# Transformer blocks on one core: the first key and query stack in halves, queries loaded by SyncE in two lots, the quantizer's maximum without GpSimd

## The chip, the cores and the metric

The kernel runs on one core of one Trainium2 chip. A core has TensorE (PE: matmuls, and PEld: its weight loads), VectorE (DVE), ScalarE (ACT), GpSimd (POOL) and SyncE (SP), which work through their own programs in order and wait for each other by semaphores, and 16 DMA engines that all queues share. Time is device microseconds of a whole execution; several executions are timed and their median counts. A profile is taken of one execution more.

## The reference

Two pre-norm transformer blocks on x of 4 batches x 512 tokens x 128 features, 16 heads of 8. Cut to what matters:

```python
# layer 0: latent attention (causal), then an int4-quantized linear layer with a low-rank term
c_kv = xn @ W_dkv.T
q_lat = einsum(q, k_eff)                       # q = xn @ W_dq.T @ W_uq.T
attn = softmax(where(causal, q_lat @ c_kv.T / sqrt(8), -inf))
x = x + (attn @ c_kv) @ v_eff                  # per head
scale = max(abs(kernel)) / 7; w = clip(round(kernel / scale), -8, 7) * scale
x = x + layernorm(x) @ w + bias + (layernorm(x) @ a) @ b
# layer 1: attention with circulant projections (not causal), then a spiking feed-forward
Q, K, V = circulant(xn, wq_c) + wq_b, circulant(xn, wk_c) + wk_b, circulant(xn, wv_c) + wv_b
x = x + circulant(softmax(Q K.T / sqrt(8)) @ V, wo_c) + wo_b
y = square(relu(layernorm(x) @ W_fc.T)) @ W_proj.T
x = x + mean over 5 steps of spikes of a leaky integrate-and-fire neuron driven by y
```

## The kernel before, in words

The program is written engine by engine, with the order of all work computed ahead. **A phase** is the attention of one batch in one layer; there are eight, in the order of PHASES: layer 0 of batches 0, 1, 2, layer 1 of batch 0, layer 0 of batch 3, layer 1 of batches 1, 2, 3. A phase has 16 **slots**: four groups of four heads, times four blocks of 128 keys. In a slot TensorE makes four E tiles or fewer (scores with keys on partitions, line 751), ACT takes their exponentials (line 1117), and TensorE multiplies the exponentials by the values (line 833). Six slots ahead (LEAD) TensorE makes the same scores with queries on partitions, the M units (line 769), and VectorE takes their row maxima (line 920). Both are masked by line 788 in layer 0. When a group's maxima are complete, in a group's slot 2 for the next group, VectorE splits them, TensorE turns them (line 809), ACT copies them out (line 1126), and SyncE sends them by two DMAs of 4 KB into two extra rows of the query stack (`load_max_rows`, line 438). The next group's first E tile waits for these.

Scores are taken in bf16 from **stacks**: q and k are each split into three bf16 parts, high, middle and low, and six products of parts lie under each other in `q_stack` and `k_stack`, 48 rows for each half of the partitions. So a stack is written by 12 DMAs for q and 12 for k, 64 KB each: six with the high part, four with the middle, two with the low one. There are two stacks of each; the phases take turns. The parts come about as follows: TensorE multiplies the normalised, turned x by the weights (line 681), ACT writes the high part and a full copy (lines 1152, 1153), GpSimd subtracts and splits the rest (`split`, lines 545 to 551). For the very first stack VectorE splits k and SyncE loads q (`load_first_q`); every later stack is loaded by GpSimd alone (`load`, line 525), q before k, right after the last E tile that reads what the stack held before.

All else are **side steps**: the table SIDE_AT gives each a place in slots (13.5 is the middle of slot 13), for all engines alike, and `order_of(s)` sorts the work of a slot. Chain "q" is layer 0's normalisation and projections of a batch; "m" adds the attention to x (line 573, GpSimd), normalises, applies the linear layer and makes layer 1's projections; "e" is the end of a batch; "w" prepares weights. GpSimd's normalisations are four operations each (line 516). START is what comes before the first M unit. Among the weights the int4 scale needs the largest absolute value of a matrix: VectorE reduces each row (line 1075), GpSimd reduces over partitions (line 603), `int4_weight` does the rest. GpSimd also loads the circulant vectors, biases and feed-forward weights (lines 617 to 626 and 600).

Each engine takes its program strictly in order, so a wait holds everything behind it. Score tiles go through four PSUM banks that ACT reads and three that VectorE reads.

## Time and profile before

| | us |
|---|---|
| median of 3 timed executions | 522.21 |
| lowest and highest | 521.07, 523.5 |
| profiled execution | 527.24 |
| its span, first to last instruction | 525.4 |
| busy: TensorE | 418.6 |
| busy: VectorE | 357.1 |
| busy: ACT | 291.9 |
| busy: GpSimd | 268.9 |

The mean granted clock of TensorE was 0.886 of full speed. Busy times overlap, so they don't add up to the span; what ends the wait of the engine that everything else waits for has to be read from the chain of waits and the engines' rows. In the rows of an engine in order of time the columns are the start and the length in us, engine and line, operation, what it writes and reads, the count of merged instructions, and in brackets the engine's idle time before and what ended it.

### The profile page before, as it was taken

How to read it: one execution, taken by the hardware profiler on the slowest of the kernel's cores; microseconds unless marked ns; L12 is line 12 of the kernel's file. 1: busy time of each engine (PE TensorE's matmuls, PEld its weight loads, DVE VectorE, ACT ScalarE, POOL GpSimd, SP SyncE). 2: the span in 40 equal slices, each digit the busy share in tenths (PEclk: the TensorE clock that was granted, in tenths of full speed). 3: DMA queues.
4: the chain of work that ended last, by engine and by line, in shares of the span. 5: the costliest groups of instructions: out<-in, count | busy, mean ns of one | idle time of the engine just before them, and what ended most of it. 6: DMA issues, size and time to landing. Idle time of an engine off the chain costs nothing.

```text
span 525.4 us, 9614 instructions
## 1 busy us (share of the span) xinstructions
PE 418.6 (80%) x3621; PEld 175.4 (33%) x3621; DVE 357.1 (68%) x775; ACT 291.9 (56%) x610; POOL 268.9 (51%) x387
## 2 busy tenths in 40 slices
PE   4407979979996889799958988779989879888582
PEld 2203434545452433123524423122222312232241
DVE  3407567657775689796755588698887698955225
ACT  2200645756663467578647346576858666778220
POOL 6940595594479548702983249542791130306005
PEclk9755888988998799899998869798999999999865
DMA  3490143081018002900540004500180000000000
GB/s 89 67 108 19 51 92 43 2 113 32 2 37 108 2 2 47 96 2 2 84 41 2 2 1 84 59 2 2 28 95 1 2 2 21 2 1 2 20 1 20
DMA packets 18966, 18.23 MB, mean 35 GB/s; under 512 B 8376, under 2 KB 15752, under 8 KB 18920
## 3 DMA queue, kind: packets, MB, share of 16 engines
q0 software_dynamic: 9440, 13.04, 18.4%
q1 hardware_dynamic: 9480, 4.57, 4.4%
q8 instruction: 29, 0.48, 0.4%
q14 instruction: 17, 0.14, 0.1%
HBM read 3.59 MB, written 1.05 MB: 9 GB/s over the span
## 4 chain that ended last, share of the span: by engine, by line
PE 45%; DVE 18%; POOL 13%; DMA 9%; ACT 8%; issue 4%; SPq 1%; POOLq 0%; DVEq 0%; ACTq 0%
DVE row_max L920 13%; PE heads_bank L833 12%; PE bank_dve L769 8%; DMA q_stack<-max_rows 6%; PE bank_act L751 5%; ACT probs L1117 4%; PE bank_act L681 4%; POOL k_stack L525 4%; PE bank_act L717 3%; POOL q_stack L525 3%; DMA k_stack<-parts_k 2%; PE bank_act L703 2%; PE bank_act L648 2%; PE bank_dve L816 2%; PE bank_dve L653 2%
## 5 line engine op out<-in xcount | busy, mean ns | idle before, releaser
L920 DVE TENSOR_REDUCE row_max<-bank_dve 128x1 f32<-128x512 f32 (+2 forms) x448 | 268.8, 647 | 106.3 <-PE bank_dve L788 71.9
L1117 ACT ACTIVATE probs<-bank_act 128x512 f32<-128x512 f32 (+1 forms) x448 | 225.2, 575 | 116.3 <-PE bank_act L788 65.7
L769 PE MATMUL bank_dve<-k_stack,q_stack 48*128 48x512 bf16 (+3 forms) x512 | 160.1, 368 | 39.4 <-DVE row_max L920 18.6
L751 PE MATMUL bank_act<-q_stack,k_stack 50*128 50x512 bf16 (+3 forms) x512 | 140.5, 363 | 20.9 <-DMA q_stack<-max_rows 19.5
L833 PE MATMUL heads_bank<-probs,v_ones 128*18 128x512 f32 (+3 forms) x1024 | 122.9, 552 | 0.2 <-ACT probs L1117 0.2
L769 PEld LDWEIGHTS bank_dve<-k_stack,q_stack 48*128 48x128 bf16 x512 | 44.9, 97 | 178.0 <-DVE row_max L920 129.4
L788 PE MATMUL bank_act<-mask_kq,pick 64*128 64x128 bf16 (+1 forms) x512 | 55.2, 216 | 0.0
L788 PE MATMUL bank_dve<-mask_qk,pick 64*128 64x64 bf16 (+1 forms) x512 | 54.5, 218 | 0.0
L525 POOL DMA_DIRECT2D k_stack<-parts_k x96 | 53.5, 565 | 0.6 <-POOL parts_q L551 0.3
L751 PEld LDWEIGHTS bank_act<-q_stack,k_stack 50*128 50x128 bf16 x512 | 38.8, 97 | 40.8 <-DMA q_stack<-max_rows 21.3
L545 POOL TENSOR_TENSOR rest<-full_q,parts_q 128x512 f32<-128x512 f32 x8 | 9.2, 1154 | 79.0 <-ACT full_q L1157 44.5
L525 POOL DMA_DIRECT2D q_stack<-parts_q x84 | 47.6, 574 | 2.5 <-POOL parts_k L551 2.2
L788 PEld LDWEIGHTS bank_act<-mask_kq,pick 64*128 64x128 bf16 x512 | 42.0, 101 | 9.1 <-issue 4.0
L788 PEld LDWEIGHTS bank_dve<-mask_qk,pick 64*128 64x128 bf16 x512 | 40.3, 102 | 6.4 <-issue 2.4
L591 POOL TENSOR_SCALAR spikes<-drive 128x512 bf16<-128x512 f32 x4 | 6.8, 1700 | 60.0 <-ACT drive L1108 60.0
L594 POOL TENSOR_SCALAR spikes<-membrane 128x512 bf16<-128x512 f32 x15 | 23.9, 1601 | 14.3 <-DVE membrane L1033 14.1
L833 PEld LDWEIGHTS heads_bank<-probs,v_ones 128*18 128x18 f32 x1024 | 18.0, 98 | 28.9 <-ACT probs L1117 11.3
L1126 ACT COPY max_rows<-bank_act 32x128 bf16<-32x128 bf16 x32 | 8.1, 252 | 34.0 <-PE bank_act L809 33.9
L516 POOL TENSOR_SCALAR normed_m<-x,mean_var_m,rstd_m 128x128 f32<-128x128 f32 x32 | 25.0, 794 | 0.8
L717 PE MATMUL bank_act<-hidden,proj_t 128*128 128x256 f32 x64 | 16.7, 407 | 3.3 <-ACT hidden L1174 3.0
L703 PE MATMUL bank_act<-normed_t_e,fc_t 128*128 128x512 f32 x28 | 18.3, 740 | 0.8 <-ACT normed_t_e L1108 0.8
L505 POOL TENSOR_SCALAR var_eps_m<-mean_var_m 128x4 f32<-128x4 f32 x8 | 1.6, 197 | 33.8 <-DVE mean_var_m L952 33.8
(182 smaller groups left out, 435.2 us busy)
## 6 DMA issues: line engine op xcount, KB each, us to landing
k_stack<-parts_k POOLq DMA_DIRECT2D x96, 64.0 KB, 4.6
q_stack<-parts_q POOLq DMA_DIRECT2D x84, 64.0 KB, 3.6
x_normed<-in_L_attn_x_dram SPq DMA_DIRECT2D x4, 256.0 KB, 2.8
x_added<-in_L_attn_x_dram SPq DMA_DIRECT2D x4, 256.0 KB, 3.5
q_stack<-max_rows SPq DMA_DIRECT2D x64, 4.0 KB
out_dram<-result SPq DMA_DIRECT2D x4, 256.0 KB, 2.3
q_stack<-parts_q SPq DMA_DIRECT2D x12, 64.0 KB
v_bias<-in_L_attn_wv_b_dram POOLq DMA_DIRECT2D x4, 64.0 KB, 9.6
```

The lines of the kernel that those rows point to most:

```text
L516: last = pool.tensor_scalar(normed[k][:, b, :], x[:, b, :], mean_var[k][:, b, 0:1], rstd[k][:, b:b + 1], ALU.subtract, ALU.mult)
L525: pool.dma_start(stack[first:first + HEAD_DIM, :, :], parts[t][HALF * half:HALF * half + HALF, part, :]).then_inc(loaded, 16)
L594: pool.tensor_scalar(spikes[:, k - 1, :], membranes[k % 2][:], -THRESHOLD, None, ALU.is_lt).then_inc(spike_ready, 1)
L681: pe.matmul(bank[:], w[:], normed_t["q" if l == 0 else "m2"][:], start=True, stop=True).then_inc(act_full, 1)
L703: pe.matmul(bank[:], fc_t[:, f * P:(f + 1) * P], normed_t["e"][:], start=True, stop=True).then_inc(act_full if use in ACT_AT else dve_full, 1)
L717: last = pe.matmul(bank[:, 0:TOKENS // 2], proj_t[:, f, :], hidden[:, f, cols], start=(f == 0), stop=(f == CHUNKS - 1))
L751: return pe.matmul(bank_of(("E", slot, t))[:, k * width:(k + 1) * width], k_stack[n][lo:lo + ROWS, pair, kb * P:(kb + 1) * P], q_stack[n][ ...
L769: return pe.matmul(bank_of(("M", slot, u))[:, k * width:(k + 1) * width], q_stack[n][lo:lo + MAX_ROW, pair, qb * P:(qb + 1) * P], k_stack[ ...
L788: return pe.matmul(bank_of(fill)[:, begin:begin + width], weights, moving, start=False, stop=narrow)
L833: last = pe.matmul(heads_bank[32 * j:32 * j + V_COLS, first:TOKENS], v_ones[n][:, kb * COUPLES + g2, gp, j, :], probs[slot % P_RING][:, be ...
L920: dve.tensor_reduce(to, scores, AX_X, ALU.max).then_inc(dve_read, 1)
L1117: act.activation(probs[slot % P_RING][:, begin:begin + len(js) * width], act_bank(use)[:, 0:len(js) * width], ACT.Exp).then_inc(act_read, 1)
```

## The change

*First stack in halves.* The first stack's 24 loads become 48 of half the size: first those of head pairs 0 to 3, then those of pairs 4 to 7. M units of slot 0 wait for the first half alone, those of slot 8 for the second. For this the first batch's projection weights exist once more in an order in which a half lies together (`first_w`, `put_first`). SyncE loads the halves of q, GpSimd those of k.

*First two batches' parts.* ACT writes the high part and signals it by itself (`first_high`), VectorE subtracts from the PSUM bank, ACT casts the middle part, VectorE makes the low one. The second batch's q and k move from slots 0 and 1 into START, and START turns the first x ahead of `weights_3`. Parts have two buffers. GpSimd computes the first inverse deviation ahead of the masks; VectorE's memsets of `v_ones` come first.

*Later stacks.* GpSimd loads k at the start of a phase. SyncE loads q, behind the max rows of a phase's slot 2 (high part) and of its slot 6 (middle and low); the second stack's q stays on GpSimd.

*Weights.* SyncE takes over the circulant vectors, biases and feed-forward weights, in slots 2, 6, 10 and 14 of the first phase or behind the first stack. The largest absolute value goes by a transpose, a reduction on VectorE, and a product with a row of ones; `int4` comes 5 slots sooner.

*GpSimd's normalisation* is two operations on all four blocks.

Cut to its core:

```diff
-    ("w", 0): {"absmax": 0.2, "hankel": 4.8, "int4": 7.9, "low_rank": 10.9, "circulants": 12.9, "bias_order": 12.9,
+    ("w", 0): {"absmax_row": 0.2, "absmax_all": 1.2, "int4": 2.9, "low_rank": 10.9, "circulants": 12.9, "bias_order": 12.9,
                "bias_columns": 16.9, "fc_turned": 28.5, "proj_turned": 30.2},
-    ("q", 1): {"q": 0.5, "k": 1.5, "v": 2.9},
+    ("q", 1): {"v": 2.9},
...
-                       for _t, _part, _after in (("q", 0, 0.1), ("q", 1, 0.6), ("q", 2, 1.1),
-                                                 ("k", 0, 1.6), ("k", 1, 2.2), ("k", 2, 2.7))}
+                       for _t, _part, _after in (("q", 0, 2.6), ("q", 1, 6.6), ("q", 2, 6.7),
+                                                 ("k", 0, 0.1), ("k", 1, 0.9), ("k", 2, 1.6))}
+SIDE_AT[LOADS[1]] |= {"load_q0": 0.8, "load_q1": 0.85, "load_q2": 0.87}
...
-START = [("q", "norm", 0), ("w", "weights_turned", 0), ("w", "weights_1", 0), ("w", "weights_2", 0),
-         ("w", "weights_3", 0), ("q", "scale", 0), ("q", "norm", 1), ("q", "turn", 0), ("q", "q", 0), ("q", "k", 0),
-         ("q", "v", 0), ("q", "scale", 1), ("q", "turn", 1)]
+START = [("q", "norm", 0), ("w", "weights_turned", 0), ("w", "weights_1", 0), ("q", "scale", 0), ("w", "weights_2", 0),
+         ("q", "turn", 0), ("w", "weights_3", 0), ("q", "norm", 1), ("q", "scale", 1), ("q", "q", 0), ("q", "k", 0),
+         ("q", "v", 0), ("q", "turn", 1), ("q", "q", 1), ("q", "k", 1)]
...
+        def first_rows(t, h, part):
+
+            for term, half in loads_of(t, part):
+                to, first = HALF * half + term * HEAD_DIM, HALF * half + HALF // 2 * h
+                yield ((q_stack if t == "q" else k_stack)[0][to:to + HEAD_DIM, PAIR_HALF * h:PAIR_HALF * (h + 1), :],
+                       parts[(t, 0)][first:first + HALF // 2, part, :])
...
-            def load_first_q(part):
-                if part == 0:
+            def load_first_q(h, part):
+                if h == 0 and part == 0:
+                    sp.wait_ge(first_high["q"], 1)
+                elif h == 0 and part == 1:
                     sp.wait_ge(act_read, ACT_AT[("q", "q", 0)] + 1)
-                else:
-                    sp.wait_ge((middle_ready, low_ready)[part - 1][(0, "q")], 1)
-                for term, half in loads_of("q", part):
-                    first = HALF * half + term * HEAD_DIM
-                    sp.dma_start(q_stack[0][first:first + HEAD_DIM, :, :], parts["q"][HALF * half:HALF * half + HALF, part, :]
-                                 ).then_inc(first_q_loaded, 16)
+                elif h == 0:
+                    sp.wait_ge(low_ready[(0, "q")], 1)
+                for dst, src in first_rows("q", h, part):
+                    sp.dma_start(dst, src).then_inc(first_loaded[("q", h)], 16)
...
+            def load_q(chain, part, run):
+                number, n = LOADS.index((chain, run)), LOADS.index((chain, run)) % 2
+                l = 0 if chain == "q" else 1
+                if part == 0:
+                    sp.wait_ge(act_full, last_tile((number - 1) * PHASE_SLOTS - 1) + 1)
+                    sp.wait_ge(act_read, ACT_AT[(chain, "q", run)] + 1)
+                elif part == 1:
+                    sp.wait_ge(middle_ready[(l, "q")], run - 1 if chain == "q" else run + 1)
+                else:
+                    sp.wait_ge(low_ready[(l, "q")], run + 1)
+                for term, half in loads_of("q", part):
+                    first = HALF * half + term * HEAD_DIM
+                    sp.dma_start(q_stack[n][first:first + HEAD_DIM, :, :],
+                                 parts[("q", n)][HALF * half:HALF * half + HALF, part, :]).then_inc(q_loaded[n], 16)
+            def load_late(slot):
+                def spread(dst, src):
+                    sp.dma_start(dst, src.rearrange("(o n) -> o n", o=1).to_broadcast([P, P])).then_inc(late_loaded, 16)
+                if slot == 2:
+                    spread(linear_bias[:], ffn_bias)
+                    spread(out_bias[:], wo_b)
...
+            for h in range(2):
+                for part in range(3):
+                    load_first_q(h, part)
+            for w, c in enumerate((wq_c, wk_c, wv_c, wo_c)):
+                twice = circ_ap[w:w + 1, :].rearrange("o (r n) -> o r n", r=2)
+                for r in range(2):
+                    sp.dma_start(twice[:, r, :], c.rearrange("(o n) -> o n", o=1)).then_inc(doubled, 16)
+            for k, b in enumerate((wq_b, wk_b)):
+                sp.dma_start(bias_rows[:, k, :], b.rearrange("(o n) -> o n", o=1)).then_inc(hankel_loaded, 16)
             load_max_rows(0)
+            sp.wait_ge(doubled, 16 * 8)
+            for w in range(4):
+                window = bass.AP(tensor=circ_ap.tensor, offset=w * 2 * P, ap=[[1, P], [1, P]])
+                sp.dma_start(hankel[:, w, :], window).then_inc(hankel_loaded, 16)
 
             for s in range(SLOTS):
                 if s in X_ADDED_STEPS:
...
                 for kind, what in order:
                     if kind == "max":
                         load_max_rows(what)
+                    elif kind == "side" and what[1].startswith("load_q") and LOADS.index((what[0], what[2])) > 1:
+                        load_q(what[0], int(what[1][-1]), what[2])
+                load_late(s)
...
+            inverse_std("q", 0)
...
-                for b in range(BLOCKS):
-                    last = pool.tensor_scalar(normed[k][:, b, :], x[:, b, :], mean_var[k][:, b, 0:1], rstd[k][:, b:b + 1],
-                                              ALU.subtract, ALU.mult)
-                last.then_inc(normed_ready[k], 1)
+                means = mean_var[k][:, :, 0:1].to_broadcast([P, BLOCKS, P])
+                scales = rstd[k][:].rearrange("p (b o) -> p b o", o=1).to_broadcast([P, BLOCKS, P])
+                pool.tensor_tensor(normed[k][:], x[:], means, ALU.subtract).then_inc(centred, 1)
+                runs_centred[0] += 1
+                pool.wait_ge(centred, runs_centred[0])
+                pool.tensor_tensor(normed[k][:], normed[k][:], scales, ALU.mult).then_inc(normed_ready[k], 1)
...
             def load_stack(chain, t, part, run):
                 number = LOADS.index((chain, run))
-                if number > 1 and t == "q" and part == 0:
+                if number > 1 and t == "q":
+
+                    return
+                if number == 1:
+                    if part == 0:
+                        pool.wait_ge(first_high[t], 2)
+                    elif part == 1:
+                        pool.wait_ge(act_read, ACT_AT[("q", t, 1)] + 1)
+                    else:
+                        pool.wait_ge(low_ready[(0, t)], 2)
+                elif t == "k" and part == 0:
                     pool.wait_ge(act_full, last_tile((number - 1) * PHASE_SLOTS - 1) + 1)
                 load(t, number, part)
...
+            def load_first_k(h, part):
+                if h == 0 and part == 0:
+                    pool.wait_ge(first_high["k"], 1)
+                elif h == 0 and part == 1:
+                    pool.wait_ge(act_read, ACT_AT[("q", "k", 0)] + 1)
+                elif h == 0:
+                    pool.wait_ge(low_ready[(0, "k")], 1)
+                for dst, src in first_rows("k", h, part):
+                    pool.dma_start(dst, src).then_inc(first_loaded[("k", h)], 16)
+
+            inverse_std("q", 1)
+            for h in range(2):
+                for part in range(3):
+                    load_first_k(h, part)
...
-                if slot % PHASE_SLOTS == 0 and u == 0 and k == 0:
-                    if slot == 0:
-                        pe.wait_ge(first_q_loaded, STACK_DONE)
+                if slot in (0, PHASE_SLOTS // 2) and u == 0 and k == 0:
+                    for t in "qk":
+                        pe.wait_ge(first_loaded[(t, slot // (PHASE_SLOTS // 2))], STACK_DONE)
+                elif slot % PHASE_SLOTS == 0 and u == 0 and k == 0:
+                    number = slot // PHASE_SLOTS
+                    pe.wait_ge(k_loaded[n], (number + 1) // 2 * STACK_DONE)
+                    if number == 1:
+                        pe.wait_ge(second_q_loaded, STACK_DONE)
                     else:
-                        pe.wait_ge(q_loaded[n], (slot // PHASE_SLOTS + 1) // 2 * STACK_DONE)
-                    pe.wait_ge(k_loaded[n], (slot // (2 * PHASE_SLOTS) + 1) * STACK_DONE)
+                        pe.wait_ge(q_loaded[n], number // 2 * STACK_DONE)
...
+                elif name == "absmax_row":
+                    pe.wait_ge(absmax_ready, 1)
+                    last = pe.transpose(bank[0:1, 0:P], absmax[:], ident[:])
+                elif name == "absmax_all":
+                    pe.wait_ge(minus_made, 2)
+                    pe.wait_ge(dve_read, DVE_AT[("w", "absmax_row", 0)] + 1)
+                    last = pe.matmul(bank[:, 0:1], ones_row[:], peak[:], start=True, stop=True)
...
+                elif (chain, step) == ("w", "absmax_row"):
+                    dve.wait_ge(dve_full, DVE_AT[("w", "absmax_row", 0)] + 1)
+                    dve.tensor_reduce(peak[:], dve_bank(("w", "absmax_row", 0))[0:1, 0:P], AX_X, ALU.max).then_inc(dve_read, 1)
...
+            side("q", "norm", 0)
+            side("q", "scale", 0)
+            side("q", "norm", 1)
+            dve.memset(heads_bank[:], 0.0).then_inc(heads_free, 1)
+            dve.wait_ge(act_full, ACT_AT[("q", "turn", 0)] + 1)
+            side("q", "scale", 1)
+            for n in range(2):
+                for t in "qk":
+                    dve.wait_ge(first_high[t], n + 1)
+                    dve.tensor_tensor(first_rest[t][:], act_bank(("q", t, n))[:], parts[(t, n)][:, 0, :], ALU.subtract
+                                      ).then_inc(rest_ready[(0, t)], 1)
+                    dve.wait_ge(act_read, ACT_AT[("q", t, n)] + 1)
+                    dve.tensor_tensor(parts[(t, n)][:, 2, :], first_rest[t][:], parts[(t, n)][:, 1, :], ALU.subtract
+                                      ).then_inc(low_ready[(0, t)], 1)
+            dve.wait_ge(w_loaded[2], 16 * 4)
+            dve.tensor_reduce(absmax[:], raw_int4[:], AX_X, ALU.max, apply_absolute_value=True).then_inc(absmax_ready, 1)
...
+                    if number < 2:
+                        act.copy(split_parts[:, 0, :], bank[:]).then_inc(first_high[step], 1)
+                        act.wait_ge(rest_ready[(0, step)], number + 1)
+                        act.copy(split_parts[:, 1, :], first_rest[step][:]).then_inc(act_read, 1)
```

What stands on SyncE around the third stack (in the phase that begins with slot 16), before:

```order
L438 DMA q_stack<-max_rows 2x8x128 [waits act_read]
L438 DMA q_stack<-max_rows 2x8x128
L399 DMA x_added<-in_L_attn_x_dram 128x4x128 [waits x1_ready]
L438 DMA q_stack<-max_rows 2x8x128 [waits act_read]
L438 DMA q_stack<-max_rows 2x8x128
```

and of after:

```order
L457 DMA q_stack<-max_rows 2x8x128 [waits act_read]
L457 DMA q_stack<-max_rows 2x8x128
L472 DMA q_stack<-parts_q 8x8x512 [waits act_read,act_full]
L472 DMA q_stack<-parts_q 8x8x512 x5
L418 DMA x_added<-in_L_attn_x_dram 128x4x128 [waits x1_ready]
L457 DMA q_stack<-max_rows 2x8x128 [waits act_read]
L457 DMA q_stack<-max_rows 2x8x128
L472 DMA q_stack<-parts_q 8x8x512 [waits middle_ready_q0]
L472 DMA q_stack<-parts_q 8x8x512 x3
L472 DMA q_stack<-parts_q 8x8x512 [waits low_ready_q0]
L472 DMA q_stack<-parts_q 8x8x512
```

The first lot of queries now stands behind the max rows of slot 2 and ahead of the wait for x1, the second behind the max rows of slot 6.

GpSimd at the same turn (the split of k, the loads, then x of chain "m"), before:

```order
L545 TENSOR_TENSOR rest<-full_k,parts_k 128x512 [waits act_read,low_ready_q0]
L548 TENSOR_SCALAR parts_k<-rest 128x512 [waits rest_ready_k0]
L551 TENSOR_TENSOR parts_k<-rest,parts_k 128x512 [waits middle_ready_k0]
L525 DMA q_stack<-parts_q 8x8x512 [waits act_full,low_ready_k0]
L525 DMA q_stack<-parts_q 8x8x512 x11
L525 DMA k_stack<-parts_k 8x8x512 x12
L573 TENSOR_TENSOR x<-x_added,heads 128x512 [waits x_added_loaded,dve_read]
```

and of after:

```order
L620 TENSOR_TENSOR rest<-full_k,parts_k 128x512 [waits act_read,low_ready_q0]
L623 TENSOR_SCALAR parts_k<-rest 128x512 [waits rest_ready_k0]
L626 TENSOR_TENSOR parts_k<-rest,parts_k 128x512 [waits middle_ready_k0]
L593 DMA k_stack<-parts_k 8x8x512 [waits act_full,low_ready_k0]
L593 DMA k_stack<-parts_k 8x8x512 x11
L649 TENSOR_TENSOR x<-x_added,heads 128x512 [waits late_loaded,x_added_loaded,dve_read]
```

Twelve loads are gone from between the split and the addition of x.

GpSimd at the beginning, from the second inverse deviation to the second stack, before:

```order
L617 DMA circ_twice<-in_L_attn_wo_c_dram 16x8 x2
L545 TENSOR_TENSOR rest<-full_q,parts_q 128x512 [waits act_read]
L548 TENSOR_SCALAR parts_q<-rest 128x512 [waits rest_ready_q0]
L551 TENSOR_TENSOR parts_q<-rest,parts_q 128x512 [waits middle_ready_q0]
L525 DMA k_stack<-parts_k 8x8x512 [waits act_read,low_ready_q0]
L525 DMA k_stack<-parts_k 8x8x512 x5
L525 DMA k_stack<-parts_k 8x8x512 [waits middle_ready_k0]
L525 DMA k_stack<-parts_k 8x8x512 x3
L525 DMA k_stack<-parts_k 8x8x512 [waits low_ready_k0]
L525 DMA k_stack<-parts_k 8x8x512
```

and of after:

```order
L559 TENSOR_TENSOR rstd_q<-var_eps_q,minus_half 128x4 [waits eps_added_q]
L687 DMA k_stack<-parts_k 8x4x512 [waits first_high_k]
L687 DMA k_stack<-parts_k 8x4x512 x5
L687 DMA k_stack<-parts_k 8x4x512 [waits act_read]
L687 DMA k_stack<-parts_k 8x4x512 x3
L687 DMA k_stack<-parts_k 8x4x512 [waits low_ready_k0]
L687 DMA k_stack<-parts_k 8x4x512 x13
L593 DMA q_stack<-parts_q 8x8x512 [waits first_high_q]
L593 DMA q_stack<-parts_q 8x8x512 x5
L593 DMA q_stack<-parts_q 8x8x512 [waits act_read]
```

The split has left GpSimd, the keys come in 24 half loads, and the second stack's loads follow right behind.

## Rows read from the trace of the kernel before

**Rows 1.** The page's busy times, shares of the span and instructions of each engine.

```profile
PE 418.6 (80%) x3621; PEld 175.4 (33%) x3621; DVE 357.1 (68%) x775; ACT 291.9 (56%) x610; POOL 268.9 (51%) x387
```

**Rows 2.** The page's chain of waits that ended last, by engine.

```profile
PE 45%; DVE 18%; POOL 13%; DMA 9%; ACT 8%; issue 4%; SPq 1%; POOLq 0%; DVEq 0%; ACTq 0%
```

**Rows 3.** The chain of waits to 75 us: start, length, what.

```profile
12.98 2.06 PE bank_act L681 x2
...
26.35 12.41 DMA k_stack<-parts_k
...
38.90 0.29 PE bank_dve L769 x2
...
50.84 1.81 DMA q_stack<-max_rows
...
54.26 2.02 PE bank_act L681 x2
...
57.93 1.12 PE bank_act L681 x2
```

**Rows 4.** SyncE in order of time, 0 to 62 us.

```profile
16.16 7.91 SPq L425 DMA_DIRECT2D q_stack<-parts_q  x12
```

**Rows 5.** GpSimd in order of time, 0 to 40 us.

```profile
16.22 1.15 POOL L545 TENSOR_TENSOR rest<-full_q,parts_q 128x512 f32<-128x512 f32 x1 [0.24 <-ACT full_q L1153]
...
20.03 6.88 POOL L525 DMA_DIRECT2D k_stack<-parts_k  x12 [0.30 <-POOL parts_q L551]
...
31.91 0.56 POOL L626 DMA_DIRECT2D raw_proj<-in_L_ffn_W_proj_dram  x1
```

**Rows 6.** A stretch: busy time by engine, granted clock, DMA share, GB/s.

```profile
28.00:30.00 2.00, 0.00 (x0) 0.00 (x0) 0.00 (x0) 0.00 (x0) 2.00 (x4) 0.50 1.06 96
```

**Rows 7.** Two turns: GpSimd, ACT's max rows, the chain's landing.

```profile
104.15 6.84 POOL L525 DMA_DIRECT2D q_stack<-parts_q  x12 [0.30 <-POOL parts_k L551]
110.98 6.66 POOL L525 DMA_DIRECT2D k_stack<-parts_k  x12
...
152.66 6.78 POOL L525 DMA_DIRECT2D q_stack<-parts_q  x12 [0.30 <-POOL parts_k L551]
...
156.20 0.25 ACT L1126 COPY max_rows<-bank_act 32x128 bf16<-32x128 bf16 x1 [0.50 <-PE bank_act L809]
...
110.93 4.60 DMA q_stack<-max_rows
```

**Rows 8.** TensorE's waits for max rows: whole span, 38 to 110, 450 to 526 us.

```profile
PE bank_act L751 <- DMA q_stack<-max_rows: 19.5, 10, 2.8
...
PE bank_act L751 <- DMA q_stack<-max_rows: 4.5, 3, 2.5
...
PE bank_act L751 <- DMA q_stack<-max_rows: 1.1, 1, 1.1
```

**Rows 9.** TensorE in order of time, at four stops.

```profile
115.57 0.61 PE L751 MATMUL bank_act<-q_stack,k_stack 50*128 50x512 bf16 x2 [2.31 <-DMA q_stack<-max_rows]
...
161.77 0.39 PE L751 MATMUL bank_act<-q_stack,k_stack 50*128 50x512 bf16 x2 [2.31 <-DMA q_stack<-max_rows]
...
169.45 0.23 PE L769 MATMUL bank_dve<-k_stack,q_stack 48*128 48x128 bf16 x1 [2.13 <-DVE row_max L920]
...
274.91 0.63 PE L648 MATMUL bank_act<-ident,normed_m 128*128 128x128 f32 x4 [2.69 <-POOL normed_m L516]
```

**Rows 10.** The page's loads of keys (us to landing) and two GpSimd groups.

```profile
k_stack<-parts_k POOLq DMA_DIRECT2D x96, 64.0 KB, 4.6
...
L545 POOL TENSOR_TENSOR rest<-full_q,parts_q 128x512 f32<-128x512 f32 x8 | 9.2, 1154 | 79.0 <-ACT full_q L1157 44.5
...
L516 POOL TENSOR_SCALAR normed_m<-x,mean_var_m,rstd_m 128x128 f32<-128x128 f32 x32 | 25.0, 794 | 0.8
```

**Rows 11.** Two stretches behind a stop: busy times, clock, DMA share, GB/s.

```profile
114.00:118.00 4.00, 2.43 (x26) 1.04 (x28) 0.69 (x1) 1.57 (x3) 3.98 (x8) 0.65 1.12 109
118.00:122.00 4.00, 4.00 (x42) 1.65 (x37) 2.69 (x11) 1.88 (x5) 3.45 (x5) 0.50 0.70 105
```

162 lines of the change are left out of this document (78 added, 84 removed).

## The prediction

> **What bounds the kernel now.** I read the page first, then the chain of waits, then each engine in order of time. TensorE is busy for 80% of the span [rows 1] and leads the chain with 45%, VectorE follows with 18%, GpSimd with 13% and DMA with 9% [rows 2]: TensorE comes nearest to setting the pace, so the question is where it stands still. Two places answer it.
>
> The **beginning**. TensorE's first score is at 38.90 us, and the chain shows what it waited for: the last keys of the first stack, whose transfer took 12.41 us from 26.35 on [rows 3]. SyncE issues the queries from 16.16 us [rows 4]; GpSimd issues no key before 20.03, because it first splits the queries (from 16.22), and right behind the keys it sends weights that nobody needs yet, to 32 us [rows 5]. From 28 to 30 us the DMA engines are full (share 1.06) at 96 GB/s [rows 6]: the late keys stood in a queue.
>
> The **turns of the phases**. GpSimd issues a stack's 24 loads in one go, 13.5 us (104.15 to 117.64). Among them SyncE sends the row maxima that the next group's first exponentials need: 8 KB, which landed after 4.60 us [rows 7], where with the queues nearly idle it was 1.81 [rows 3]. TensorE stood for such rows 10 times, 19.5 us in all [rows 8]. Four further stops come of GpSimd being late with its other work behind the loads: 7.8 us together, the first 2.13 us (VectorE stood for x, added on GpSimd after its loads, and TensorE for VectorE), the last 2.69 [rows 9].
>
> **Part by part.** The sum is made against the profiled execution, 527.24 us (span 525.4 and 1.8 around it); the median of the runs shown is 522.21, 5.0 less, and I take the same difference off both.
>
> *First parts.* Before, ACT wrote high part and full copy, then the split followed. Now the high part alone releases loads, and VectorE subtracts straight from PSUM, so GpSimd splits nothing here. TensorE turns x ahead of weights_3, which brings the first query product about one microsecond forward from 12.98 [rows 3]. The memsets that VectorE now makes ahead of its statistics are covered by TensorE's weight products, which the turn stands behind in any case. So I put the high queries at 14.6 us (SyncE's loads began at 16.16) and the high keys at 16.8, instead of 20.03.
>
> *Halves.* The first scores need 12 half loads each of queries and keys. GpSimd's twelve issues took 6.88 us [rows 5], so the last key of the first half leaves near 23.6 instead of 26.35. No row shows a half load. It lands at best after the 4.6 us median of key loads [rows 10], at worst after the 12.41 of the full queue. Half the bytes are in front now, and 0.9 MB of spread and feed-forward weights are gone from behind, so I take the near end: 28 us instead of 38.76, **10.8 us** won (2.8 to 10.8, and 12 if a half load issues or lands faster than a whole one).
>
> *What is then late.* From the first score to the first max rows' way there are 11.9 us of the same work (38.90 to 50.84 [rows 3]), so they set out near 40. By then GpSimd is still issuing: 24 half loads and the second stack's 24 whole ones, 48 x 0.57 = 27 us, to about 44. So these rows pay a turn's 4.60 us and not 1.81: **2.8 us back**. On SyncE they also stand behind 24 half loads (16 us at the 7.91 us for twelve [rows 4]) and ten small ones; SyncE is free near 36, so this costs nothing unless those drag by 4 us. The first exponentials start near 45.
>
> *The second batch's q and k.* Their products, 2.02 and 1.12 us on the chain among the first tiles [rows 3], move into the wait for the stack: **3.1 us** (0 if the first scores, which queue behind them on TensorE, are held up; they should end near 24). Before 110 us TensorE stood for max rows three times, 4.5 us [rows 8]; the two stops that fall among the second stack's loads lose their cause, since it is in by 47: **3.0 us** (2 to 3.9).
>
> *Absolute maximum.* A transpose, a one-column product and two small VectorE operations stand among the first tiles in place of the GpSimd reduction, which delayed nobody. **0.5 us lost** (0 to 1).
>
> *Turns.* GpSimd issues 12 key loads instead of 24: 6.7 us less. SyncE takes the queries, six after the max rows of a phase's slot 2, six after those of slot 6. Before, the max rows were copied 3.5 us after the first load in the earliest case (156.20 against 152.66 [rows 7]) and 6 to 8 us after it in the other five; now the last key load is issued by about then, and only its bytes are ahead. The stops at the six turns sum to 13.9 us (19.5 less 4.5 before 110 us and 1.1 at the very end [rows 8]), 2.3 each. A landing halfway between 1.81 and 4.60 takes 1.4 us off each, one that is free takes off all; with most rows leaving behind the keys I count **10 us** (0 to 13.9). The four stops behind GpSimd are each shorter than the 6.7 us that it wins, and a normalisation becomes two operations like L545's 1.15 us for four of 0.79 [rows 10], 0.9 us less: **6 us** of the 7.8 (3 to 7.8).
>
> *Clock.* After such a stop TensorE's granted clock falls: 0.65 in the mean of 114 to 118 us and 0.50, that is 1.2 GHz, to 122 [rows 11]. Two products that take 0.39 us at 161.77 take 0.61 at 115.57 [rows 9]. Eight stops with some 4 us of this behind each would give back 9 us were TensorE alone the bound there; VectorE often is beside it, so I take **4 us** (0 to 9).
>
> Sum: 10.8 - 2.8 + 3.1 + 3.0 - 0.5 + 10 + 6 + 4 = 33.6 us. 527.2 becomes 494, and 522.2 becomes **489**.
>
> **A rule that speaks against it.** The max rows are slow exactly while other queues run [rows 7]. The Trainium skill's page "DMA: Bandwidth & Descriptors", section "Issuing engines are not separate DMA queues", says that transfers started by different engines run on the same 16 DMA engines and interleave, and that starting them from several saves issue time alone. The share above 1.0 [rows 11] agrees with that. By this rule moving the queries to SyncE would shorten no landing; the result is the first rival's, while the sum above rests on the queries' later place.
>
> **Rivals.**
> 1. *The stops stay.* The keys alone keep the DMA engines busy when the max rows leave, and SyncE's six query loads come right on top of them. For it: the share rises to 1.12 while GpSimd issues at an even pace [rows 11], so there is a queue behind the last issue. Against: half the bytes have moved behind the max rows. Then 13 of the 14 us of turns and clock are lost: 502. Chance 0.17.
> 2. *The first half is held up by the second.* SyncE and GpSimd together issue 64 KB of half loads in some 0.6 us, about 105 GB/s, more than the full engines moved [rows 6]. If the second half's queries, from 22 us on, push the first half's keys back by 6 us, the time is 495. Chance 0.13.
> 3. *The queries come too late, and it is slower.* The second lot leaves after the max rows of slot 6, and the next phase's first maxima are in slot 10. A slot is 2.9 us (16 of them from 115.57 to 161.77 [rows 9]), so there are 10 us, less some 4 for six issues: a landing of over 6 us stops TensorE, which takes all in order, with exponentials, sums and maxima queued behind, and VectorE and ACT with it. SyncE's wait for x1 at the start of slot 6 can push the lot too. With the 12.41 us of the full queue [rows 3] it would be 6 us at each of six turns, 36 us, and the 14 us of turns and clock not won: 489 + 50 = 539. It is slower than before from a landing of about 10 us on. In the median whole loads took 4.6 us [rows 10], hence chance 0.04.
> 4. *No change*: what the stops lose comes back as VectorE's time, second in the chain [rows 2], and the beginning is DMA's. 521. Chance 0.03.
>
> **How the numbers follow.** The forecast, 489, has 0.63. Its own ends: with all upper bounds 46 us are won, 476; with turns and clock as forecast and the rest at its lower bounds 18, 504. The range 475 to 507 takes in rivals 1 and 2; some 0.15 is left out, on both sides. A measurement of this kernel can't tell a change within 0.5% (2.6 us) from none. Faster by more: 0.93 (forecast, rivals 1 and 2). Within: 0.03. Slower: 0.04.
>
> **What would show it.** The first score near 28 us and the first exponentials near 45, with the first max rows landing in 4 to 5 us. At the turns a load run of 6.7 us on GpSimd, max rows landing in about 3 us, TensorE's wait for them under 6 us in all instead of 19.5, x added some 6 us sooner after the loads begin, and no stretch of 0.50 like that to 122 us. Wrong would be: a wait of TensorE for queries in slot 10 of a phase; a first score later than 33 us; the max rows' wait where it was; or row maxima as the releaser of stops as long as the ones that went.

## The result, and the profile after

The changed kernel takes **505.47 us** (median of 4 executions, 502.92 to 507.96) where the kernel before takes 522.86 on the same chip (4 executions, 521.07 to 529.52): a ratio of **0.968, interval 0.961 to 0.975**. Forecast were 489 us in a range of 475 to 507. The direction is right and the time lies in the range, but 17.4 us were won where the working came to 33.6. The profiled execution took 505.88 us, 21.4 less than the profiled one before.

Three lines of the page: span, TensorE's busy time, shares of the chain by engine (before: [rows 1, 2]).

```profile
span 504.1 us, 9627 instructions
PE 416.2 (83%) x3624; PEld 175.3 (35%) x3624; DVE 362.0 (72%) x782; ACT 292.5 (58%) x614; POOL 199.4 (40%) x269
PE 51%; DVE 27%; ACT 7%; DMA 4%; POOL 4%; issue 3%; SPq 1%; POOLq 0%; DVEq 0%; ACTq 0%
```

TensorE's busy time is 2.4 us less, so what was won is waiting: GpSimd fell from 13% of the chain to 4%, DMA from 9% to 4%.

The beginning in the chain of waits of the kernel after (start, length, what):

```profile
16.66 6.15 POOL k_stack L687 x11
22.81 5.14 DMA k_stack<-parts_k
28.09 0.29 PE bank_dve L841 x2
...
40.08 8.00 DMA q_stack<-max_rows
48.32 0.61 PE bank_act L819 x2
```

Against [rows 3]: the first score is at 28.09 us instead of 38.90. But the first group's max rows, 8 KB, take 8.00 us to land where they took 1.81, and the first exponentials' score is at 48.32 instead of 52.90. Of 10.8 us won, 4.6 are left. What the queues did meanwhile, SyncE and GpSimd in order of time:

```profile
14.52 17.23 SPq L445 DMA_DIRECT2D q_stack<-parts_q  x24
...
39.32 1.42 SPq L457 DMA_DIRECT2D q_stack<-max_rows  x2
45.20 1.78 SPq L504 DMA_DIRECT2D hankel<-circ_twice  x4
...
29.77 6.67 POOL L593 DMA_DIRECT2D q_stack<-parts_q  x12
36.43 6.65 POOL L593 DMA_DIRECT2D k_stack<-parts_k  x12
```

GpSimd sent the second stack's 24 loads from 29.77 to 43.08 us, so most of them stood ahead of the max rows, which left at 40.08, and the rest came beside them. From 38 to 48 us the DMA view has (queue: packets, MB, share of 16 engines):

```profile
q0 software_dynamic: 663, 0.86, 82.0%
q1 hardware_dynamic: 380, 0.13, 8.9%
```

GpSimd's queue holds 82% of the engines, SyncE's, with the max rows in it, 9%.

The turns, TensorE's stops in order of time with the releaser in brackets, and the sum of its waits for max rows (us, times, longest):

```profile
147.86 0.61 PE L819 MATMUL bank_act<-q_stack,k_stack 50*128 50x512 bf16 x2 [2.10 <-DMA q_stack<-max_rows]
248.59 0.63 PE L713 MATMUL bank_act<-ident,normed_e 128*128 128x128 f32 x4 [0.92 <-POOL normed_e L586]
252.20 1.08 PE L713 MATMUL bank_act<-ident,normed_m 128*128 128x128 f32 x4 [0.64 <-POOL normed_m L586]
...
PE bank_act L819 <- DMA q_stack<-max_rows: 10.3, 4, 6.9
```

Where the waits for max rows were 19.5 us in 10 stops [rows 8], 3.4 us are left beside the first group's 6.9; the stops behind GpSimd [rows 9] have shrunk to 0.9 and 0.6 us.

Unforeseen is the end. Every engine closes its program with an instruction called DRAIN. The line that closes the program (L257 after, L252 before), by engine: durations in ns as least, median, greatest; then the time of start. The first three are of after, the last three of before.

```profile
L257 POOLq DRAIN  x1: 11810/11810/11810, 492.0 to 492.0; - x1
L257 SPq DRAIN  x1: 13/13/13, 499.0 to 499.0; - x1
L257 SPq EVENT_SEMAPHORE  x1: 17/17/17, 504.0 to 504.0; - x1
...
L252 POOLq DRAIN  x1: 6902/6902/6902, 518.3 to 518.3; - x1
L252 SPq DRAIN  x1: 7/7/7, 524.6 to 524.6; - x1
L252 SPq EVENT_SEMAPHORE  x1: 17/17/17, 525.4 to 525.4; - x1
```

SyncE, the last to work, is done at 499.0 us, yet the program closes at 504.0: GpSimd's closing DRAIN ran from 492.0 to 503.8. Before, it lasted 6.9 us instead of 11.8 and ended 0.6 us behind SyncE.

The two executions can be laid side by side at the points where ACT copies a group's max rows (L1126 before, L1216 after; group numbers count from 0). The rows of groups 5, 28 and 31, before first:

```profile
110.00 0.25 ACT L1126 COPY max_rows<-bank_act 32x128 bf16<-32x128 bf16 x1 [0.50 <-PE bank_act L809]
430.96 0.25 ACT L1126 COPY max_rows<-bank_act 32x128 bf16<-32x128 bf16 x1 [0.43 <-PE bank_act L809]
477.00 0.25 ACT L1126 COPY max_rows<-bank_act 32x128 bf16<-32x128 bf16 x1
...
100.72 0.25 ACT L1216 COPY max_rows<-bank_act 32x128 bf16<-32x128 bf16 x1 [1.49 <-PE bank_act L881]
403.08 0.25 ACT L1216 COPY max_rows<-bank_act 32x128 bf16<-32x128 bf16 x1
450.77 0.25 ACT L1216 COPY max_rows<-bank_act 32x128 bf16<-32x128 bf16 x1
```

Starts in us:

| place | before | after | won so far |
|---|---|---|---|
| first score | 38.90 | 28.09 | 10.8 |
| first exponentials' score | 52.90 | 48.32 | 4.6 |
| max rows of group 5 | 110.00 | 100.72 | 9.3 |
| max rows of group 28 | 430.96 | 403.08 | 27.9 |
| max rows of group 31 | 477.00 | 450.77 | 26.2 |
| end of the program | 525.4 | 504.1 | 21.3 |

So the turns (group 5 to 28) gave 18.6 us between these two executions, close to the forecast 20; the beginning and the end fell short.

### The profile page after: what moved, and what is told of

Same layout as the page of the kernel before. It is cut to its first block, busy times and chain, and to the rows that moved or that the text cites. A ratio compares the mean times of both kernels' runs of the same rounds, so it can differ in the third digit from the quotient of the medians.

```text
span 504.1 us, 9627 instructions
## 1 busy us (share of the span) xinstructions
PE 416.2 (83%) x3624; PEld 175.3 (35%) x3624; DVE 362.0 (72%) x782; ACT 292.5 (58%) x614; POOL 199.4 (40%) x269
## 4 chain that ended last, share of the span: by engine, by line
PE 51%; DVE 27%; ACT 7%; DMA 4%; POOL 4%; issue 3%; SPq 1%; POOLq 0%; DVEq 0%; ACTq 0%
DVE row_max L1000 19%; PE heads_bank L905 14%; PE bank_dve L841 10%; PE bank_act L819 5%; ACT probs L1207 4%; PE bank_act L749 3%; PE bank_act L785 3%; DMA q_stack<-max_rows 3%; PE bank_dve L718 3%; PE bank_dve L860 2%; PE bank_act L713 2%; PE bank_act L771 2%; PE bank_dve L888 2%; POOL k_stack L687 1%; PE bank_act L860 1%
## 5 line engine op out<-in xcount | busy, mean ns | idle before, releaser
L819 PE MATMUL bank_act<-q_stack,k_stack 50*128 50x512 bf16 (+3 forms) x512 | 137.8, 357 | 11.7 <-DMA q_stack<-max_rows 10.3
L905 PE MATMUL heads_bank<-probs,v_ones 128*18 128x512 f32 (+3 forms) x1024 | 121.4, 545 | 0.2 <-ACT probs L1207 0.2
L860 PE MATMUL bank_act<-mask_kq,pick 64*128 64x128 bf16 (+1 forms) x512 | 54.1, 211 | 0.0
L819 PEld LDWEIGHTS bank_act<-q_stack,k_stack 50*128 50x128 bf16 x512 | 38.0, 95 | 30.5 <-issue 10.8
L593 POOL DMA_DIRECT2D k_stack<-parts_k x84 | 47.1, 568 | 1.9 <-POOL parts_k L626 1.9
L860 PEld LDWEIGHTS bank_act<-mask_kq,pick 64*128 64x128 bf16 x512 | 40.8, 99 | 8.2 <-issue 2.7
L620 POOL TENSOR_TENSOR rest<-full_q,parts_q 128x512 f32<-128x512 f32 x6 | 6.9, 1155 | 67.7 <-ACT full_q L1255 49.9
L905 PEld LDWEIGHTS heads_bank<-probs,v_ones 128*18 128x18 f32 x1024 | 18.0, 97 | 26.2 <-issue 10.0
L1216 ACT COPY max_rows<-bank_act 32x128 bf16<-32x128 bf16 x32 | 8.1, 252 | 25.9 <-PE bank_act L881 25.9
L687 POOL DMA_DIRECT2D k_stack<-parts_k x24 | 13.1, 555 | 4.9 <-ACT parts_k L1246 4.9
```

The source lines that it names most:

```text
L593: pool.dma_start(stack[first:first + HEAD_DIM, :, :], parts[(t, n)][HALF * half:HALF * half + HALF, part, :]).then_inc(loaded, 16)
L687: pool.dma_start(dst, src).then_inc(first_loaded[("k", h)], 16)
L819: return pe.matmul(bank_of(("E", slot, t))[:, k * width:(k + 1) * width], k_stack[n][lo:lo + ROWS, pair, kb * P:(kb + 1) * P], q_stack[n][ ...
L860: return pe.matmul(bank_of(fill)[:, begin:begin + width], weights, moving, start=False, stop=narrow)
L905: last = pe.matmul(heads_bank[32 * j:32 * j + V_COLS, first:TOKENS], v_ones[n][:, kb * COUPLES + g2, gp, j, :], probs[slot % P_RING][:, be ...
```

## The experiments

All are edits of the changed kernel; ratios are to the kernel before, timed on the same chip. The changed kernel itself, run again twice, gave 508.23 us (0.966, 0.959 to 0.972) and 506.31 (0.965, 0.960 to 0.971), with the same closing DRAIN of 11.81 us and first landings of 7.27 and 7.68 us.

### Who holds the first max rows up

My theory was that their small packets wait behind something: the ten small loads that SyncE issues ahead of them, or GpSimd's second stack. First the small loads behind:

```diff
+            load_max_rows(0)
             for w, c in enumerate((wq_c, wk_c, wv_c, wo_c)):
...
-            load_max_rows(0)
```

> The ten small loads (circulant vectors twice, two biases) go behind the first max rows on SyncE instead of ahead of them. Theory A: the max rows wait in SyncE's own queue behind these small transfers, each of which waits for a packet of GpSimd's second stack: landing 8.0 falls to 4.5 to 5 us, the first score for the exponentials comes at about 45 instead of 48.3, the time is 3 us less. Theory B: only GpSimd's second-stack loads delay them: landing stays at 7 to 8 us, the time does not change.

Measured: 503.74 us, ratio 0.959 (0.952 to 0.966). The landing is still 6.42 us. That is some 1 us shorter, but in the runs below that leave the loads of the beginning alone it lies anywhere from 6.8 to 9.0 us, so little or nothing of it need be the small loads' doing. The median's gain over the changed kernel is within the intervals. Then the second stack's first load waits until the rows have landed:

```diff
+                    if t == "q" and part == 0:
+                        pool.wait_ge(max_loaded[0], 32)
                     if part == 0:
                         pool.wait_ge(first_high[t], 2)
```

> GpSimd starts the second stack's 24 loads only when the first max rows have landed; the small loads stay ahead of them. A and B both: landing about 2 us, the first score for the exponentials at about 42.3, 6 us earlier. What is given back: the second stack's loads now run from 42 to 56 us, under the second group's max rows (set out near 52), which then land in 4 to 5 us instead of under 2 and stop TensorE by 1 to 2.5 us as in the kernel before. Net 3 to 5 us less than the changed kernel. If the time does not fall at all, the first stop was not on the path.

Measured: 502.54 us, ratio 0.954 (0.948 to 0.959). Its chain of waits, and TensorE's stop at the second group:

```profile
40.23 1.82 DMA q_stack<-max_rows
51.74 5.98 DMA q_stack<-max_rows
...
57.77 0.61 PE L821 MATMUL bank_act<-q_stack,k_stack 50*128 50x512 bf16 x2 [3.19 <-DMA q_stack<-max_rows]
```

The landing is 1.82 us, as in [rows 3], with the small loads still ahead on SyncE: the second stack was the cause. But its loads then met the second group's rows, which took 5.98 us. Both edits together:

> Both edits. Theory A and B: landing of the first max rows 1.8 us, as with idle queues; the small loads then run with the second stack's. As the second edit alone within 1 us (3 to 5 us less than the changed kernel), since with GpSimd's loads out of the way the small ones cost little; if the small loads matter without GpSimd's traffic too, 1 us better than that.

Measured: 509.67 us, ratio 0.967 (0.961 to 0.973). This expectation fell. Its chain:

```profile
45.39 4.94 DMA circ_twice<-in_L_attn_wo_c_dram
...
54.42 7.87 DMA q_stack<-max_rows
```

Now the small loads go while GpSimd's run, and SyncE, which waits for them before `hankel`, holds the second group's rows behind that wait. At last the second stack in two steps, q behind the first group's rows, k behind the second's:

```diff
                     if part == 0:
+                        pool.wait_ge(max_loaded["qk".index(t)], 32)
                         pool.wait_ge(first_high[t], 2)
```

> The changed kernel, with GpSimd's loads of the second stack held: q until the first group's max rows have landed, k until the second group's have. Theory (the 8.0 us landing is the wait of small packets behind GpSimd's 4 KB packets): the first landing is 1.8 us as with the wait for q alone (there 1.82 and then 5.98 for the second group), the second is under 3 us, the stop at the second group's exponentials falls from 3.2 us to under 1 us, and the run is 2 to 4 us under the one with q's wait alone: ratio 0.946 to 0.951. Rival (what is saved at the second group is taken back by VectorE, which has the row maxima of the groups after it to make, or by k's loads meeting the third group's rows): ratio 0.952 to 0.957, no better than with q's wait alone.

Measured: 501.23 us, ratio 0.952 (0.945 to 0.959). The first landing is 1.79 us, the first exponentials' score stands at 42.20 instead of 48.32, and no wait for max rows in the run is over 2.0 us (4.0 in all, 4 times). In the profile group 5 is copied at 95.45 us, where the kernel with q's wait alone has 99.41 and the changed kernel 100.72. The landings came as the theory said; the ratio, 0.952 against 0.954 with q's wait alone, is at the rival's end and within the intervals.

### What the halves are worth

The first scores wait for both halves:

```diff
-                        pe.wait_ge(first_loaded[(t, slot // (PHASE_SLOTS // 2))], STACK_DONE)
+                        for h in range(2):
+                            pe.wait_ge(first_loaded[(t, h)], STACK_DONE)
```

> The changed kernel, but the first scores wait for both halves of the first stack. If the halves won what the first score shows (10.8 us, forecast as such), the first score comes near 36 us instead of 28.1 and the run ends 7 to 8 us later, ratio near 0.981. Rival: the max rows of the first group are what the halves only hand the time to; copied near 47 us they then set out when GpSimd's queue has emptied, land in 1.8 to 3 us instead of 7 to 8, and the first exponentials' score comes near 50 us instead of 48; then the run ends only 1 to 3 us later than the changed kernel, ratio 0.967 to 0.971.

Measured: 511.58 us, ratio 0.972 (0.965 to 0.979). TensorE's first score and its first exponentials, and the landing in the chain:

```profile
38.55 0.29 PE L842 MATMUL bank_dve<-k_stack,q_stack 48*128 48x128 bf16 x2 [17.27 <-DMA q_stack<-parts_q]
...
50.53 1.80 DMA q_stack<-max_rows
52.59 0.61 PE L819 MATMUL bank_act<-q_stack,k_stack 50*128 50x512 bf16 x2 [0.67 <-DMA q_stack<-max_rows]
```

The rival's mechanism holds: the halves bring the first score forward by 10.5 us (38.55 to 28.09), and the landing takes 6.2 of that back (8.00 against 1.80). The first exponentials lose 4.3 us, and at group 31 the copies are 2.7 us apart from the second repeat of the changed kernel (454.64 and 451.93). The ratio, 0.972, is just above the rival's 0.971 and well under 0.981.

### What the turns are worth, by place and by engine

The later queries back on GpSimd, at their old places ahead of the keys:

```diff
-                       for _t, _part, _after in (("q", 0, 2.6), ("q", 1, 6.6), ("q", 2, 6.7),
-                                                 ("k", 0, 0.1), ("k", 1, 0.9), ("k", 2, 1.6))}
+                       for _t, _part, _after in (("q", 0, 0.1), ("q", 1, 0.6), ("q", 2, 1.1),
+                                                 ("k", 0, 1.6), ("k", 1, 2.2), ("k", 2, 2.7))}
...
-                    elif kind == "side" and what[1].startswith("load_q") and LOADS.index((what[0], what[2])) > 1:
-                        load_q(what[0], int(what[1][-1]), what[2])
...
```

> The changed kernel with the later queries back on GpSimd, at their old places ahead of the keys; the first stack, the parts, the weights and the normalisation stay as changed. Theory (the turns gave 18.7 us of the difference, from max-row copy 6 to copy 28): the gain between those copies goes, so the time is 16 to 20 us above the changed kernel's, a ratio of 0.99 to 1.005; the rows of TensorE show 2 to 2.5 us of wait for the max rows at the turns again, in 5 or 6 places. Rival (the gain in the middle came from GpSimd's lighter normalisation and from the weights, the queries' place counts little): under 8 us above the changed kernel, a ratio under 0.985. For the end: GpSimd's closing DRAIN took 11.8 us in every run with the new program and 6.9 us in the kernel before; if its length follows the number of loads that GpSimd issues (120 in the changed kernel, 204 here and 180 of the stacks' before), it is near 7 us here, else it stays at 11.8 us.

Measured: 509.03 us (median of three executions), ratio 0.971 (0.962 to 0.980), some 3 us above the changed kernel's ratio and within the intervals. The profiled execution was longer than these, 515.12 us. In it TensorE waits for max rows 9 times, 20.0 us, 11.6 of them at the turns, where the second repeat of the changed kernel has 2.1; group 31 is copied at 465.18 us, 13.3 later than there, with a granted clock of 0.891 against 0.900. The closing DRAIN is 7.9 us, so 3.9 us come back at the end. The 3 us of the ratio and these 3.9 make some 7 us that the program loses inside (an estimate), so the 13.3 are not to be taken as the worth of the change. The expected 16 to 20 us missed: the DRAIN explains 3.9 of it, and the query loads alone don't carry the 18.6 us of the turns. Next, only the engine goes back and the places stay:

```diff
-                    elif kind == "side" and what[1].startswith("load_q") and LOADS.index((what[0], what[2])) > 1:
-                        load_q(what[0], int(what[1][-1]), what[2])
...
```

> The changed kernel with the later queries on GpSimd again, but at the changed kernel's places: behind the keys, the high part behind the second slot of a phase and the rest behind its sixth. With the old places they cost 12.4 us between the max-row copies 6 and 31 in the profile. If the place made the gain (two bursts in front of the max rows became three smaller ones), the copies run as in the changed kernel, within 3 us at copy 31, and TensorE's waits for max rows stay under 11 us in sum. If the other queue made it (GpSimd's own work and its 4 KB packets kept apart), half or more of the 12.4 us is lost, with the waits near 20 us in sum or GpSimd's normalisations late. For the end: GpSimd's closing DRAIN took 11.81 us where its queue moved 7.11 MB, 7.88 us at 11.85 MB and 6.90 us at 13.04 MB, that is 0.83 us less for each MB more; this kernel's queue moves 11.85 MB as well, so 7.9 us, and the time behind SyncE's last instruction is 1.0 us instead of 4.9 us. Ratio by the place 0.957 to 0.964, by the queue 0.967 to 0.978.

The 12.4 us in it are not against the changed kernel: between the copies counted 6 and 31 the old places took 352.0 us and the changed kernel 341.3 to 343.6 in three executions, so 8.4 to 10.7. Three executions had a median of 505.84 us (0.965, 0.958 to 0.972); the profiled one took 686 us and gives no rows to compare, so the same kernel ran again:

> The changed kernel with the later queries on GpSimd, at the changed kernel's places, once more, because the profiled execution of the first time was disturbed (its timed runs gave 0.965). Place theory: max-row copies within 3 us of the changed kernel's at copy 31, and its waits for max rows beyond the first group's under 4 us in sum; then the closing DRAIN of 7.9 us makes the whole 1 to 4 us shorter than the changed kernel, ratio 0.957 to 0.965. Queue theory: 6 us or more behind at copy 31, with waits for max rows of 2 us in the turns, ratio 0.965 to 0.975.

Measured: 507.24 us, ratio 0.967 (0.963 to 0.970), beside 506.31 of the changed kernel. GpSimd at the first turn, TensorE's stop there, the sum of its waits for max rows, and the closing DRAIN:

```profile
93.78 6.78 POOL L591 DMA_DIRECT2D k_stack<-parts_k  x12 [0.30 <-POOL parts_k L621]
100.55 3.34 POOL L591 DMA_DIRECT2D q_stack<-parts_q  x6
...
105.03 0.39 PE L814 MATMUL bank_act<-q_stack,k_stack 50*128 50x512 bf16 x2 [2.14 <-DMA q_stack<-max_rows]
...
PE bank_act L814 <- DMA q_stack<-max_rows: 18.9, 10, 5.7
...
L257 POOLq DRAIN  x1: 7892/7892/7892, 497.3 to 497.3; - x1
```

The stops are back: 18.9 us in 10 places where the second repeat of the changed kernel has 9.9 in 4; at the turns 11.9 us against 2.1. So the place theory fell: on GpSimd the later places leave the stops as long as the old ones (11.6). GpSimd works through its list and sends six query loads from 100.55 us on, while the max rows leave (copied at 99.62); in SyncE's program they stand behind the rows. That this order is the reason is argued. There is a second difference, which no run separates: the packets of six query loads and of what goes beside them, from SyncE (the changed kernel, 111 to 121 us) and from GpSimd (112 to 120 us).

```profile
DMA packets 475, 0.43 MB, mean 43 GB/s; under 512 B 87, under 2 KB 473, under 8 KB 473
...
DMA packets 326, 0.43 MB, mean 53 GB/s; under 512 B 228, under 2 KB 228, under 8 KB 324
```

From SyncE the queries go in packets of 512 B to 2 KB, 386 of them, from GpSimd in 96 of 2 to 8 KB. Group 31 is copied at 456.46 us, 4.5 later than with SyncE. What the old places cost beyond that is 0.971 against 0.967 in the ratios, 2 us and within the intervals; the 8.7 us between the two profiles hold the lower clock of one of them too. Over the whole run the engine is worth nothing: what SyncE wins in the turns, 4.5 us, the longer DRAIN takes at the end, 3.9 us.

### GpSimd's normalisation

Four operations instead of two, as before the change:

```diff
-                pool.tensor_tensor(normed[k][:], x[:], means, ALU.subtract).then_inc(centred, 1)
...
-                pool.tensor_tensor(normed[k][:], normed[k][:], scales, ALU.mult).then_inc(normed_ready[k], 1)
+                for b in range(BLOCKS):
+                    last = pool.tensor_scalar(normed[k][:, b, :], x[:, b, :], mean_var[k][:, b, 0:1], rstd[k][:, b:b + 1],
+                                              ALU.subtract, ALU.mult)
+                last.then_inc(normed_ready[k], 1)
```

> The changed kernel with GpSimd's normalisation in four operations as before. Each of 13 normalisations takes 4 x 0.80 us instead of 2 x 1.04 us, 1.1 us longer. Theory (GpSimd has slack at most of them): 0 to 3 us on the run, ratio 0.965 to 0.972, with the stops of TensorE for normalised x that were 0.9 and 0.6 us near 249 and 252 us longer by up to 1.1 us each. Rival (every normalisation is on the path, since the side steps wait one behind the other): 13 x 1.1 = 14 us, ratio near 0.99. GpSimd's closing DRAIN stays at 11.8 us by its bytes.

Measured: 509.34 us, ratio 0.968 (0.960 to 0.977): some 1.5 us above the changed kernel's ratio, inside the theory's 0 to 3 us. The rival's 0.99 is out; with these intervals no more can be told. TensorE's waits for what GpSimd normalises grow to 2.0 us (3 times) and 1.9 us (once).

### The closing DRAIN

First suspicion: the reduction over partitions that the change took from GpSimd. In the kernel before it had 8.1 us of idle time in front of it that no wait explains, which the DRAIN might now pay. So it is put back, into a tile that nothing reads:

```diff
+                    if n == 1:
+                        pool.wait_ge(absmax_ready, 1)
+                        pool.partition_all_reduce(unused[:], absmax[:], P, bass.bass_isa.ReduceOp.max
+                                                  ).then_inc(pool_step, 1)
...
```

> The changed kernel, and beside it the maximum over partitions that it had taken from GpSimd, once more on GpSimd, into a tile that nothing reads, at a place near 195 us where GpSimd is idle for 28 us. In the kernel before this instruction had 8.1 us of its engine's idle time in front of it, and GpSimd's closing DRAIN took 6.9 us; in the changed kernel the instruction is gone and the DRAIN takes 11.8 us, of which 4.9 us lie behind all other engines. Theory (what the instruction had to wait for is paid once, by whichever comes first of it and of the closing DRAIN): the DRAIN is 6.9 us again, the distance from SyncE's last instruction to the end falls from 4.9 us to under 1 us, and the time is 4 to 5 us under the changed kernel's, ratio 0.956 to 0.960. Rival (the DRAIN's length has to do with other parts of GpSimd's program): it stays at 11.8 us and the ratio at 0.965 to 0.968.

Measured: 516.67 us, ratio 0.983 (0.976 to 0.989), and the DRAIN stays at 11.805 us. The theory fell, and the place was ill chosen: it came near 155 us, not 195, with a normalisation waiting. GpSimd in order of time:

```profile
154.86 0.38 POOL L655 PARTITION_ALL_REDUCE unused<-absmax  x1 [5.77 <-issue]
162.03 0.19 POOL L557 TENSOR_SCALAR var_eps_m<-mean_var_m 128x4 f32<-128x4 f32 x1 [6.79 <-issue]
```

An operation of 0.38 us holds its engine for 12.9: 5.8 us ahead of it and 6.8 behind that wait for nothing the profile shows.

The kernels with more loads on GpSimd had shorter DRAINs. So 12 loads of 256 KB that nothing reads are added near its end, where GpSimd is idle and no stack is under way:

```diff
+                elif (chain, step, n) == ("e", "count", 2):
+                    for i in range(12):
+                        pool.dma_start(unused[:, i, :, :], x_in[0].rearrange("(b p) c -> p b c", p=P)).then_inc(unused_loaded, 16)
...
+            pool.wait_ge(unused_loaded, 16 * 12)
```

> The changed kernel, and beside it 12 loads of 256 KB that nothing reads, issued by GpSimd in the 14 us of its idle time near 457 us, behind the last max rows. Bytes on GpSimd's queue go from 7.11 to 10.26 MB, loads from 120 to 132. If the closing DRAIN follows the bytes (0.83 us less for each MB more, from three kernels), it is 9.2 us instead of 11.8 us, the end comes 2.3 us behind SyncE's last instruction instead of 4.9 us, and the ratio is near 0.961. If it follows the number of loads (0.055 us each), it is 11.1 us. If it has to do with something else that differs between the kernels, 11.8 us and a ratio of 0.965 to 0.968.

Measured: 502.10 us, ratio 0.958 (0.952 to 0.964). The DRAIN is **3.78 us**, and the program closes 0.2 us behind SyncE's last instruction instead of 5.0: loading 3 MB for nothing takes 4.8 us off the end. The ratio is 4 us under the changed kernel's, within the intervals. The size was foreseen by neither count. The same bytes in rows of 2 KB instead of 512 B (`"(p b) c -> p b c"`):

> As the kernel with 12 loads more on GpSimd, with the same 256 KB for each load, but in rows of 2 KB instead of 512 B, so a quarter of the rows. If the closing DRAIN falls with the bytes, it is 3.8 us as there; if it falls with the number of rows that the queue's loads consist of, it loses a quarter of 8.0 us and is near 9.8 us; if with the number of loads alone, 3.8 us as well. Median as the DRAIN says: 502 us at 3.8 us, 504 to 506 us at 9.8 us.

Measured: 506.92 us (2 executions), ratio 0.967 (0.963 to 0.972). The closing DRAINs of the queries on GpSimd at the old places, the fill and the long rows:

```profile
L258 POOLq DRAIN  x1: 7884/7884/7884, 505.1 to 505.1; - x1
...
L257 POOLq DRAIN  x1: 3781/3781/3781, 491.6 to 491.6; - x1
...
L257 POOLq DRAIN  x1: 10634/10634/10634, 494.9 to 494.9; - x1
```

Equal bytes and an equal number of loads gave 3.8 and 10.6 us: neither counts. Rows come nearest, but a quarter of the rows took 1.2 us off, not a quarter of 8.0. What exactly the DRAIN counts stays open. Shown is that 72 query loads more on GpSimd made it 3.9 us shorter, 12 loads near the end 8.0 us, and the same bytes in coarser rows 1.2 us; why is not shown.

### Both repairs

The staged second stack and the fill in one kernel, to have a version that beats both:

> The changed kernel with both repairs: GpSimd's second stack waits for max rows (q for the first group's, k for the second's), and 12 loads of 256 KB that nothing reads stand near the end of GpSimd's program. The first alone gave a ratio of 0.952, the second 0.958, the changed kernel 0.966. If they lie at different places of the path (beginning and end) they add: 0.952 - 0.008 = 0.944, that is 493 to 497 us, with a landing of 1.8 us for the first max rows and a closing DRAIN of 3.8 us. If they don't add, 0.950 to 0.953.

Measured: **497.06 us, ratio 0.948 (0.944 to 0.952)**, with a first landing of 1.82 us and a DRAIN of 3.78. It is clear of the changed kernel (0.965, 0.960 to 0.971, beside it). That it adds up in full, 0.944, is at the edge of the interval.

## Why the prediction was right or wrong, point by point

The direction, the first score and the size of the turns came as forecast. What failed were three steps of the sum: the first max rows' landing was priced too low (3.4 us), the end of the program was put at nothing without a reason (4.9), and the difference between the profiles was carried over whole to the medians (4.0). And the reason given for the turns, the later place, did not hold by itself. Forecast against measured in the profiles:

| step | forecast | measured |
|---|---|---|
| first parts and halves, first score | 10.8 | 10.8 |
| first max rows' landing | -2.8 | -6.2 |
| first phase (q and k, two stops, absolute maximum) | 5.6 | 4.7 |
| turns with their clock | 20 | 18.6 |
| last phase | 0 | -1.7 |
| end of the program | 0 | -4.9 |
| sum | 33.6 | 21.3 |

*First score.* 28.0 was forecast, 28.09 measured. The half load landed in 5.1 us, near the end I took, so the second rival (second half in front) did not come about.

*First max rows' landing, the first step that failed.* I saw that they would leave while GpSimd still issued 24 whole loads, and priced that at a turn's 4.60 us [rows 7]; it was 7.3 to 8.0. The first two experiments show the cause: without the second stack 1.8 us, without the small loads 6.4. Why this burst costs more than a turn's is not shown. Here 24 half loads and 24 whole ones came in one go, but when the 24 whole ones were held back until the first rows had landed, the second group's rows met them and still took 5.98. So the halves paid less than half of what the first score shows.

*First phase.* By group 5 it gave 4.7 of 5.6 us. The granted clock is part of the beginning: windows of the kernel after (us; busy time and instructions of PE, PEld, DVE, ACT and POOL; granted clock; DMA share and GB/s).

```profile
28.00:56.00 28.00, 18.04 (x152) 8.70 (x154) 14.42 (x31) 4.53 (x10) 15.08 (x28) 0.50 0.67 93
56.00:60.00 4.00, 4.00 (x50) 2.31 (x47) 2.69 (x8) 1.34 (x4) 0.00 (x0) 0.74 0.04 11
100.00:140.00 40.00, 36.78 (x530) 20.35 (x530) 32.42 (x77) 27.33 (x60) 17.92 (x21) 1.00 0.22 34
```

To 56 us TensorE runs at 0.50, that is 1.2 GHz. The scores that the halves bring forward are made at that level, and the clock rises only behind the first exponentials. No run here tells how much of the missing 0.9 us that is.

*Turns.* Ten for the stops, six for GpSimd's backlog and four for the clock came to 18.6 of 20; from 100 to 140 us the clock is 1.00, where [rows 11] had 0.50, and TensorE's busy time between groups 5 and 28 fell from 276.0 to 271.3 us for the same matmuls, which fits the four. (The nine that bounded them is worked out from no row.) But that the number fits is in part luck. The stated reason for the ten was the later place of the queries; on GpSimd that place left 11.9 us of stops at the turns, on SyncE 2.1. The engine made the difference, which the sum did not count on. Whether SyncE at the old places would do as well was not run. Query loads back on GpSimd at the old places cost some 7 us inside the program (an estimate from the ratio and the DRAIN) and four operations in the normalisation 0 to 3, so a good part of the 18.6 us is assigned to nothing; up to 4.0 of it may be the longer execution that was profiled before. The first rival rested on the page "DMA: Bandwidth & Descriptors", section "Issuing engines are not separate DMA queues", of the Trainium skill, by which starting transfers on another engine saves issue time alone. Here the measurement differs: with the same loads at the same slots TensorE stood 18.9 us for max rows when GpSimd issued them and 9.9 when SyncE did. Whether order in SyncE's program or the smaller packets did that is open.

*Late queries, the third rival.* No such wait of over 0.5 us exists.

*Last phase.* Nothing was forecast, 1.7 us were lost. The clock differs between the two executions, before first:

```profile
431.00:477.00 46.00, 41.89 (x271) 13.60 (x263) 36.48 (x73) 33.20 (x66) 6.25 (x8) 1.00 0.03 8
...
404.00:452.00 48.00, 44.75 (x277) 14.35 (x273) 36.64 (x72) 34.21 (x69) 6.22 (x6) 0.94 0.03 7
```

From group 28 to 31 the changed kernel took 47.6 to 47.7 us in three executions, each with a clock of 0.93 there; with the small loads behind, or with q's wait, where nothing of this phase was edited, the clock is 1.00 and it took 44.9. So the loss goes with the granted clock; what sets it there is open.

*The end, the second step that failed: it was put at nothing.* From group 31 to the end 4.9 us were lost, 4.3 of them between SyncE's last instruction and the close. The trace of before shows GpSimd's DRAIN of 6.9 us, ending 0.6 us behind SyncE. I had read everything on the way to the last instruction, but not what closes the program, and a view that puts SyncE's last wait down to TensorE's sequencer hid it. Moving loads off GpSimd, priced as pure gain, goes with a DRAIN that is longer: by 3.9 us for the 72 query loads alone, by 4.9 for the whole change.

*From profile to median, the third step that failed.* I took the same difference off both. The profiled execution of before lay 4.4 us above its median of 522.86, the one of after 0.4 above its own. So 21.4 us between the profiles are 17.4 between the medians: 4.0 of the miss. Which rows of the table above hold these 4.0 can't be told.

## What to carry to other kernels

When work is brought forward, look at what the next link will meet there: 8 KB that met another queue's burst took 8 us instead of 2 to land, and holding the burst back (ratio 0.952 against 0.966) was worth more than the halving as it stood (0.965 against 0.972, within the intervals). A later place in the schedule did not keep the query loads out of the way of the max rows while GpSimd issued them; issued by the engine that sends the max rows, and behind them, they were. Test the place and the engine apart. Read how the program closes as well: which engine's closing instruction ends last, and whether the change makes it longer.

## What the runs showed of the hardware that was not expected

- GpSimd's closing DRAIN is not constant: 11.8 us with 120 loads issued by GpSimd, 7.9 with 192, 6.9 in the kernel before, 3.8 with 12 loads of 512-byte rows more than the 120, 10.6 with the same bytes in 2 KB rows. It repeats to 0.01 us from run to run.
- A reduction over partitions on GpSimd of 0.38 us held the engine for 12.9 us (one run; in the kernel before it has 8.1 us of such idle time in front).
- 8 KB of max rows land in 1.8 us alone, in 8.0 us while GpSimd's queue keeps the DMA engines 82% busy, and in 6 to 9 us in the other runs with the second stack's loads under way (4.60 at a turn of the kernel before [rows 7]).
- The same 64 KB query loads go in packets of 512 B to 2 KB when SyncE issues them and of 2 to 8 KB when GpSimd does.
- Executions of one kernel spread by 1 to 2% with the clock that they were granted: the changed kernel took 503.8 us at 0.906 and 508.3 at 0.897. One profile is a sample of that.
